# Post-norm decoder layer: state products and masked scores on halves of TensorE's columns

## The edit

Each state product becomes two, one for output partitions 0 to 63 and one for 64 to 127, with 64 columns of weights each. Each product of scores likewise becomes two, one for each sequence of the tile, with 64 columns of keys and 64 of queries; the two blocks between the sequences are no longer computed. The scores then lie packed in PSUM, 64 columns for each tile and head, and the masks read each packed column block twice by a broadcast, against the mask's two halves. The shape and the content of `attn_w` and `ret_w` stay as they were.

```diff
+        def both(of, n):
+
+            return of.rearrange("p (j n) -> p j n", j=n).unsqueeze(2).broadcast_to([P, n, 2, SEQ])
+
+        def masked(table, n):
+
+            return c(table).rearrange("p (s n) -> p s n", s=2).unsqueeze(1).broadcast_to([P, n, 2, SEQ])
...
             def gate_matmul(g, k):
 
-                return pe.matmul(gate(g, k), gate_u[:, g, :], state[:], start=False, stop=True, skip_group_check=True)
+                for half in HALVES:
+                    mm = pe.matmul(gate(g, k)[half, :], gate_u[:, g, half], state[:], start=False, stop=True,
+                                   skip_group_check=True)
+                return mm
...
                 pe.wait_ge(featT0_a, b + 1)
                 for h in range(HEADS):
-                    at = (0 * HEADS + h) * P
-                    mm = pe.matmul(ASC[:, at:at + P], featT[:, 0, (HEADS + h) * P:(HEADS + h + 1) * P],
-                                   featT[:, 0, h * P:(h + 1) * P], start=True, stop=True)
+                    at = (0 * HEADS + h) * SEQ
+                    for half in HALVES:
+                        mm = pe.matmul(ASC[half, at:at + SEQ], featT[:, 0, (HEADS + h) * P:(HEADS + h + 1) * P][:, half],
+                                       featT[:, 0, h * P:(h + 1) * P][:, half], start=True, stop=True)
...
                     r = slice(t * P, (t + 1) * P)
-                    mm = pe.matmul(RSC[:, r], kT[:, r], qT[:, r], start=True, stop=True)
+                    for half in HALVES:
+                        mm = pe.matmul(RSC[half, t * SEQ:(t + 1) * SEQ], kT[:, r][:, half], qT[:, r][:, half],
+                                       start=True, stop=True)
...
-                dve.tensor_tensor(attn_w[:].rearrange("p t (h n) -> p (t h) n", h=HEADS),
-                                  ASC[:].rearrange("p (j n) -> p j n", j=T * HEADS),
-                                  c("causal").unsqueeze(1).broadcast_to([P, T * HEADS, P]), ALU.mult).then_inc(aw_v, 1)
+                dve.tensor_tensor(attn_w[:].rearrange("p t (h s n) -> p (t h) s n", h=HEADS, s=2),
+                                  both(ASC[:, 0:T * HEADS * SEQ], T * HEADS), masked("causal", T * HEADS), ALU.mult).then_inc(aw_v, 1)
...
-                dve.tensor_tensor(ret_w[:], RSC[:, 0:BT].rearrange("p (t n) -> p t n", t=T),
-                                  c("decay").unsqueeze(1).broadcast_to([P, T, P]), ALU.mult).then_inc(rw_v, 1)
+                dve.tensor_tensor(ret_w[:].rearrange("p t (s n) -> p t s n", s=2),
+                                  both(RSC[:, 0:T * SEQ], T), masked("decay", T), ALU.mult).then_inc(rw_v, 1)
```

More of the change, by code:

```diff
@@ L558, in attention_scores1 @@
                 for h in range(HEADS):
-                    at = (1 * HEADS + h) * P
-                    mm = pe.matmul(ASC[:, at:at + P], featT[:, 1, (HEADS + h) * P:(HEADS + h + 1) * P],
-                                   featT[:, 1, h * P:(h + 1) * P], start=True, stop=True)
+                    at = (1 * HEADS + h) * SEQ
+                    for half in HALVES:
+                        mm = pe.matmul(ASC[half, at:at + SEQ], featT[:, 1, (HEADS + h) * P:(HEADS + h + 1) * P][:, half],
+                                       featT[:, 1, h * P:(h + 1) * P][:, half], start=True, stop=True)
                 mm.then_inc(asc1_mm, 1)
```

## What the kernel has to compute

```python
# attention: running sums over the positions, which equal masked scores
S_kv = S_kv + kt[..., :, None] * vt[..., None, :]
num  = jnp.einsum('bhm,bhmd->bhd', qt, S_kv)
...
# retention over the context
scores = jnp.einsum('bld,bmd->blm', qh, kh) * mask[None, :, :]
return scores @ vh
...
# recurrence, one step for each of the 128 sequences, c is (64, 128)
ft = jax.nn.sigmoid(xt @ wf.T + c @ uf.T + bf)
it = jax.nn.sigmoid(xt @ wi.T + c @ ui.T + bi)
gt = jnp.tanh(xt @ wc.T + c @ uc.T + bc)
c = ft * c + it * gt
```

## The kernel as it stood

| | |
|---|---|
| median of 3 runs | 557.36 us |
| the profiled execution | 556.94 us, span 555.1 us |
| TensorE products (PE) | 534.9 us busy, 96%, 4126 instructions |
| TensorE weight loads (PEld) | 500.0 us busy, 90%, 4126 instructions |
| VectorE (DVE) | 462.7 us busy, 83% |
| ScalarE (ACT) | 441.4 us busy, 80% |
| GpSimd (POOL) | 323.5 us busy, 58% |
| chain that ended last | PE 84%, DVE 6%, ACT 3% |
| granted clock of TensorE | 0.991 of full |

### One profiled run, no edit

One profiled execution on the slowest core, in us unless ns is written; L12 is line 12 of the kernel. 1 busy time (PEld: TensorE's weight loads), 2 busy tenths in 40 slices (PEclk: granted clock), 3 DMA queues, 4 the chain that ended last, 5 costly groups with the idle time before them and its releaser, 6 DMA issues.

```text
span 555.1 us, 13895 instructions
## 1 busy us (share of the span) xinstructions
PE 534.9 (96%) x4126; PEld 500.0 (90%) x4126; DVE 462.7 (83%) x1851; ACT 441.4 (80%) x1392; POOL 323.5 (58%) x586
## 2 busy tenths in 40 slices
PE   8999999999999999999999999999999999999990
PEld 6788999999999999999999999999999999988880
DVE  3589888988888888888898888888888798863697
ACT  4587888888888888888888888888778887763497
POOL 1145666656666665566665666666546664772286
PEclk9999999999999999999999999999999999999996
DMA  5111111011111111111101110110100110100034
GB/s 189 48 39 48 31 40 36 19 35 38 38 38 38 38 38 38 38 31 36 36 16 32 38 38 28 47 38 28 48 26 24 31 58 1 28 13 2 11 127 166
DMA packets 21635, 23.48 MB, mean 42 GB/s; under 512 B 2401, under 2 KB 19426, under 8 KB 21474
## 3 DMA queue, kind: packets, MB, share of 16 engines
q1 hardware_dynamic: 21602, 23.08, 13.3%
HBM read 18.88 MB, written 4.19 MB: 42 GB/s over the span
## 4 chain that ended last, share of the span: by engine, by line
PE 84%; DVE 6%; ACT 3%; DMA 2%; issue 1%; POOL 1%; SPq 0%; POOLq 0%; DVEq 0%
PE gate_banks L409 13%; PE bank L403 8%; PE bank L404 7%; PE bank L405 7%; PE bank L701 5%; PE bank L667 5%; PE gate_banks L684 4%; PE bank L719 3%; PE banks L593 3%; PE banks L711 3%; PE banks L560 3%; PE bank L531 2%; PE bank L539 2%; PE banks L567 2%; PE banks L552 2%; PE banks L600 2%
## 5 line engine op out<-in xcount | busy, mean ns | idle before, releaser
L409 PE MATMUL gate_banks<-state,gate_u 128*128 128x64 f32 x768 | 101.3, 267 | 0.3 <-DVE state L2136 0.3
L409 PEld LDWEIGHTS gate_banks<-state,gate_u 128*128 128x128 f32 x768 | 96.7, 191 | 3.8 <-DVE state L2084 1.9
L1977 DVE TENSOR_SCALAR x<-bank,mv,rstd 128x128 f32<-128x128 f32 x128 | 44.1, 402 | 2.3 <-POOL rstd L2922 1.6
L2934 POOL TENSOR_TENSOR x_lo<-x1T,x_hi 128x256 fp32r<-128x256 f32 x32 | 23.6, 739 | 36.0 <-ACT x1T L1369 33.2
L403 PE MATMUL bank<-sw_hi,x_lo 128*128 128x512 f32 x96 | 41.6, 434 | 0.0
L2946 POOL TENSOR_TENSOR x_lo<-x2T_all,x_hi 128x256 fp32r<-128x256 f32 x32 | 23.6, 738 | 28.3 <-ACT x_hi L1399 24.1
L403 PE MATMUL bank<-n_hi,sw_lo 128*128 128x256 f32 x128 | 39.1, 305 | 0.0
L404 PE MATMUL bank<-sw_lo,x_hi 128*128 128x512 f32 x96 | 38.1, 397 | 0.0
L405 PE MATMUL bank<-sw_hi,x_hi 128*128 128x512 f32 x96 | 38.0, 396 | 0.0
L405 PE MATMUL bank<-n_hi,sw_hi 128*128 128x256 f32 x128 | 35.8, 280 | 0.0
L404 PE MATMUL bank<-n_lo,sw_hi 128*128 128x256 f32 x128 | 35.7, 279 | 0.0
(11 more groups left out here) (228 smaller groups left out, 1981.5 us busy)
## 6 DMA issues: line engine op xcount, KB each, us to landing
xT<-x_cols SPq DMA_DIRECT2D x32, 128.0 KB, 2.1
x_attn<-x_rows SPq DMA_DIRECT2D x32, 128.0 KB, 2.0
x_mlp<-x_rows SPq DMA_DIRECT2D x32, 128.0 KB, 2.1
ctxT<-ctx_cols SPq DMA_DIRECT2D x32, 128.0 KB, 2.1
out<-x_all SPq DMA_DIRECT2D x14, 256.0 KB, 2.0
wts<-weights SPq DMA_DIRECT2D x1, 1285.0 KB, 7.2
out<-x_all SPq DMA_DIRECT2D x4, 128.0 KB, 1.7
con<-consts SPq DMA_DIRECT2D x1, 320.0 KB, 4.5
```

The costliest lines, as they stand in the source:

```text
L409: return pe.matmul(gate(g, k), gate_u[:, g, :], state[:], start=False, stop=True, skip_group_check=True)
L1977: ins = dve.tensor_scalar(dst[:, t, :], src[t] if isinstance(src, list) else src[:, t, :], mv[n][:, t, 0:1], rstd[n][:, t:t + 1], ALU.subt ...
L2934: pool.tensor_tensor(x1_lo[:], x1T[:], x1_hi[:].bitcast(F32), ALU.subtract).then_inc(x1lo_p, 1)
```

## A guess before measuring

TensorE was taken to bound the kernel. Halves side by side would save at best 60 us; changes of array take about a third, leaving near 40, of which 23 remain after waits for VectorE and ScalarE: 534 us, range 510 to 573.

## Timing with the edit

The kernel now needs 0.64% more time.

The changed kernel takes 561.12 us (median of 19 runs, 558.49 to 565.75) against 557.72 us for the kernel before on the same chips: the ratio is 1.0064, with a 95% interval of 1.0040 to 1.0088. It is slower by 3.4 us. The traces show gains and losses inside each block, 0.79 and 0.91 us of some 15, that nearly cancel.

The account below looks back on a forecast made before the run.

Parts of the forecast that it names:

- TensorE bounds the kernel: Whole kernel: TensorE is busy 534.9 of 555.1 us, and mid-run the chain of waits passes between its products without a gap.
- a pair of halves takes about half the time of a whole product: State and score products: halves load and run side by side, saving at best 1.9 us a block, 60 us in all.
- the price of the changes between whole and half arrays: TensorE, seven groups a block: changes take back about a third of the gain, leaving near 40 us.
- VectorE and ScalarE would take back 17 us: A faster TensorE takes up VectorE's waits, then waits for VectorE and ScalarE; 23 of the 40 us are left.
- The stated way to the other side: Halves run one after the other, 0.01 us more a pair plus mode changes, about 0.5 us a block: 573 us; slower 0.31.

## Looking back

### Why the prediction was wrong

The forecast was a gain of 23 us, to 534 us; the kernel became 3.4 us slower, 561.12 us. What failed is the price of changing between whole and half arrays.

- **That TensorE bounds the kernel, and that its products lie on the chain, was right.** TensorE is busy for all of the 300 us between 100 and 400 us in both kernels, and its chain of products sets the time of a block there, 15.13 us after and 15.02 before.
- **That a pair of halves takes about half the time of a whole product was right.** Eight half products with no change of shape ahead of them take 0.23 us, 0.058 us a pair, where a whole attention score took 0.89 / 8 = 0.111 (the prediction's 0.45 / 4 is 0.113) and a whole state product 0.102. At that pace the half products of a block, 24 pairs for the state and 12 for the scores, would save 4 x (0.61 - 0.35) + (0.89 - 0.46) + (0.45 - 0.23) = 1.69 us a block, 54 us if all 32 blocks went like this one; the forecast was 60.
- **The term that failed is the price of the changes between whole and half arrays.** The prediction took them as a third of the gain, 20 us, for seven groups a block, 0.09 us a group, with no row to size them by; there are six groups, since the attention scores of both tiles stand together. They cost about 0.15 us at the start of each group of half products and about 0.15 us in the whole group behind it, 0.30 us for each of six groups, 1.8 us a block, or 58 us if all 32 blocks went like this one. That is the main cause of the outcome: it takes back all of the 1.69 us a block and a little more. With one pair of half products added amid the whole ones of the kernel before, the kernel took 569.18 instead of 557.37 us, though the pair's own work is some 0.12 us a block or 4 us in all, and no other product was touched. And with two of the changed kernel's six groups brought together by a swap in the main loop it took 554.21 us, while the same swap among whole products took 557.25: the same products, one group less, 7 us less than 561.12.
- **That VectorE and ScalarE would take back 17 us was not reached.** This term was not tested: VectorE's waits for TensorE, two of which the prediction had at 0.38 and 0.36 us, stay about as they were, 0.33 and 0.40 us, since TensorE became no faster a block. With one group less, at 14.83 us a block, TensorE still waited for VectorE only 1.5 us in all between 100 and 400 us. It was the order that brought longer waits: with the second state step right behind the attention scores TensorE waited 13.2 us for the state in that stretch, and that run took 565.63 us.
- **The stated way to the other side had the right direction and the wrong mechanism.** It let the two halves run one after the other, for some 0.01 us more a pair, and gave 573 us, with about 0.5 us a block for that and the changes together. The halves run side by side, a pair is 0.04 to 0.05 us shorter than the whole product, and the changes alone cost 1.8 us a block.

The Trainium skill, "TensorEngine Tiling (Array Packing)", Key Properties under Tiling Modes, says that changing the tiling mode, not just the tile, drains TensorE. The trace agrees in that at a change the next weight load starts together with its product and 0.32 us after the load before it, where whole loads follow each other after 0.12 us. The page gives no price; here it was 0.29 to 0.35 us for there and back over the groups looked at. Whether all of it is the draining, or part of it weights that could not be loaded ahead, no run here separates.

### What to carry to other kernels

Count the changes of array shape before counting the products: with about 0.30 us for there and back and a gain of some 0.05 us for each whole instruction (a float32 product is two), a group of fewer than six such instructions, at shapes like these, is not worth putting on halves, and one of six gains nothing. In the changed kernel only the attention scores, eight such instructions in one group, came out ahead, by 0.09 us a block; the four of the retention scores lost 0.08, and each state step of six lost 0.02 to 0.04. Bring all half products of a block together where the order allows it. Run the new order with whole products too, as a control, since an order that joins groups can also bring a product ahead of its inputs.

### What the runs showed of the hardware

Half products on the two halves of TensorE's columns do overlap, with their loads: in the changed kernel's trace they start two at a time, 0.006 to 0.007 us apart, and each float32 instruction with 64 columns of weights and 64 moving columns takes 0.029 us on average. Run one after the other at half the price of the whole state product, 0.102 us, they would take an estimated 0.051. The cost of a change falls in two places, and only half of it on the changed products: the whole products behind a group on halves, which the change never touched, became slower by 0.14 to 0.19 us a group in the changed kernel, and a table of the changed lines alone would have shown a gain of 0.79 us a block.
